# Writing out the pairs of a two-layer transformer kernel, moving one gate, and moving layer 0's first-pass mask from TensorE to VectorE

## The chip, the cores and the metric

The kernel runs on one NeuronCore of a Trainium2 chip. The metric is the device time of one execution in microseconds (us), median of several runs. All times of the trace are from one profiled execution, counted from the start of its span.

## What is computed

Two layers over x of shape 8 x 256 x 128 (2048 tokens of 128 features). Each layer normalises x and adds an attention and a mixture of eight experts to it:

```python
xn = _layernorm(x)
x = x + _L0_attn_ref(xn, ...) + _L0_ffn_ref(xn, ...)   # 16 heads of 8, window of 32 both ways; top 2 of 8 experts, gelu
xn = _layernorm(x)
x = x + _L1_attn_ref(xn, ...) + _L1_ffn_ref(xn, ...)   # 8 query heads, 2 key heads, causal; top 1 of 8 experts, relu
```

Layer 0's attention is banded: a query sees only keys at most 32 places away (`valid` in the reference sets the other scores to minus infinity before the softmax). The change concerns how that band is put on the scores from which the row maxima are taken.

## The kernel before

**Tiles and pairs.** The 8 sequences are handled as 4 pairs. Tokens are sorted by expert into tiles of 128 rows: 39 tiles in layer 0, 23 in layer 1. Pair 0 of each layer holds no tiles (the routing is worked out beside it); pairs 1 and 2 hold 15 tiles each in layer 0 and 8 in layer 1; pair 3 holds the rest, 9 and 7. Each engine has its own program, and in each one `loop` (L427) calls `pair` for pair 0, then puts pairs 1 and 2 into one hardware loop over a register, then writes out pair 3. So the jump back happens once a layer and engine, between pairs 1 and 2.

**One step of tiles** (`for t in range(tiles + 2)`). TensorE: `w1(t)` writes the hidden layer into HB (L1085), turns the rows of the next tile into XY in between (`turn_rows`, L1077), and adds the bias (L1088, 512 columns); a half-step of attention work; `turn_hidden(t-1)`, four transposes into AT (L1095); `w2(t-2)` into XY (helper line L825; its last matmul adds the bias, 128 columns); another half-step of attention work. ScalarE applies the activation and copies. VectorE's part of a tile is `gate` (L1530), which scales w2's output out of XY into `ys`; GpSimd then scatters it. `turn_rows` of a pair's first tile needs the gate of the previous pair's last tile, since both use XY.

**Attention work** is spread over the half-steps by `schedule`. A pair's units are:
- `A(b, u)`, first pass, 16 in layer 0 (b is the sequence of the pair, u two of the heads): TensorE writes scores into two banks of S (`max_scores`), VectorE reduces them to row maxima (`maxima`, L1489). S has four banks, so unit u waits for the maximum of unit u - 2. In layer 0 the scores of a unit are four matmuls of 160 columns, after two matmuls of the identity with the mask (320 columns, bfloat16), which put the band into the banks.
- `MT(b)`: after the last maximum of a sequence VectorE negates the maxima in two steps (L1501, L1503), TensorE turns them (L1008), VectorE copies them out, and a DMA puts them beside the queries.
- `B(b, j)`, second pass: scores again, the other way round, with the maxima subtracted by the matmul; ScalarE takes the exponentials (L779).
- `C(b, c)`: TensorE writes context and denominators into the one bank M, VectorE normalises (`normalise`: reciprocal L1515, multiply L1517). The next use of M waits for the multiply.
- `OUT(b)`: output projection into M (`attn_out`), added by VectorE (`add_attention`, L1446). `OUT(1)` is run at the start of the next pair, after `turn_rows(0)` and, in layer 0, the unit `A(0, 0)`.
- `P`, `VT`, `V`: projections of the next pair, and the values of this one (L1467, L960, L1479).

In layer 0 the units A(0,1) to A(1,7) fill the half-steps 2 to 17 of pairs 1 and 2, one each (half-step 10 is MT(0)); in pair 3 they reach half-step 19 of 22, and the second pass follows after the tiles. On VectorE `behind` moves each C one half-step later, so the last C of the spread half-steps stands in the first half of the last step (t = tiles + 1): C(1,0) in pairs 1 and 2 of layer 0, and in pairs 1 to 3 of layer 1. There VectorE's order is normalise, then gate. TensorE's order in layer 1 is C(1,0), w2 of the last tile, C(1,1), then the next pair.

Waits that matter: TensorE and VectorE execute their lists strictly in order; `y_done` is the gate's semaphore, `m_free` says that M may be written, `max_done` that a unit's maximum is out.

## Time and profile before

| what | value |
|---|---|
| median of 3 runs (lowest, highest) | 537.69 us (536.26, 538.14) |
| profiled execution: time, span | 535.69 us, 533.9 us |
| mean granted TensorE clock (1.00 is 2.4 GHz) | 0.912 |
| TensorE matmuls, busy share | 454.3 us, 85% |
| TensorE weight loads | 346.5 us, 65% |
| VectorE | 275.5 us, 52% |
| ScalarE | 219.7 us, 41% |
| GpSimd | 118.4 us, 22% |

The span is the profiled execution on the core; about 1.8 us of its own time lie around it. In the rows below PE is the matmuls of TensorE, PEld its weight loads (they overlap the matmuls), DVE is VectorE, ACT ScalarE, POOL GpSimd, SP the queue of most DMAs. A name like `S<-cb` gives output and input by the program's names, then partitions x elements and a count. "[x <-y]" is the engine's idle time before the instruction and what ended it; "issue" is time in which nothing that the profile shows was waited for. Matmuls are pipelined, so the time from one start to the next tells more than the length of a row.

### The profile page before, as it was taken

The numbers are of one execution on the slowest core, as the hardware profiler recorded it, in microseconds if no ns is written. First come the engines' busy times: TensorE is split into PE (matmuls) and PEld (weight loads), VectorE is DVE, ScalarE is ACT, GpSimd is POOL, SyncE is SP. The second block draws the span as 40 slices with busy tenths as digits, with TensorE's granted clock in tenths as the row PEclk, the third lists the DMA queues.
The fourth block names the chain that finished last, engine by engine and source line by source line (L and its number), as shares of the span: only waits on it lengthen the run. The fifth ranks groups of instructions, "written<-read, shape, count | busy, mean of one in ns | idle before, by whom it ended". The sixth has DMA issues, their size and how long they took to land.

```text
span 533.9 us, 11431 instructions
## 1 busy us (share of the span) xinstructions
PE 454.3 (85%) x4031; PEld 346.5 (65%) x4032; DVE 275.5 (52%) x658; ACT 219.7 (41%) x362; POOL 118.4 (22%) x132
## 2 busy tenths in 40 slices
PE   3729979799999699999799895499699979989982
PEld 2528857578777478677577674385477757667761
DVE  8776671454303455313444458667464466347254
ACT  6510035234586243587344456304125504532530
POOL 4006772012211112211112230065002111220220
PEclk9955679999999899999999997757999999999996
DMA  6659833201313101313200350698803430650005
GB/s 179 231 126 322 286 132 106 76 21 39 112 55 83 53 16 38 106 48 72 79 16 23 103 153 4 171 234 255 192 5 121 130 78 11 186 120 7 18 16 162
DMA packets 58471, 55.87 MB, mean 105 GB/s; under 512 B 7117, under 2 KB 49752, under 8 KB 58344
## 3 DMA queue, kind: packets, MB, share of 16 engines
q1 hardware_dynamic: 54904, 47.95, 32.5%
q0 software_dynamic: 3520, 7.27, 3.8%
q8 instruction: 34, 0.56, 0.4%
q14 instruction: 13, 0.11, 0.1%
HBM read 37.05 MB, written 21.87 MB: 110 GB/s over the span
## 4 chain that ended last, share of the span: by engine, by line
PE 74%; DVE 15%; issue 4%; ACT 4%; DMA 2%; SPq 1%; DVEq 0%; ACTq 0%; POOLq 0%
PE S L825 25%; PE M L825 10%; PE HB L1085 10%; PE XY L825 10%; PE AT L1095 5%; DVE vm L1515 3%; PE HB L1088 2%; PE XY L1077 1%; DVE cn L1515 1%; ACT pt L779 1%; PE S L829 1%; DMA ytr<-ytok 1%; PE M L1008 1%; PE M L934 1%; DVE pt L1201 1%
## 5 line engine op out<-in xcount | busy, mean ns | idle before, releaser
L643 POOL DMA_INDIRECT ytok<-tr x62 | 59.2, 955 | 312.3 <-DVE tr L1530 312.3
L825 PE MATMUL S<-cb 128*128 128x320 bf16 (+2 forms) x448 | 110.7, 300 | 10.3 <-ACT pt L779 2.6
L825 PE MATMUL S<-kst,qst 96*128 96x160 f32 (+2 forms) x384 | 85.2, 341 | 0.0
L1489 DVE TENSOR_REDUCE mx<-S 128x4 f32<-128x640 f32 x64 | 52.7, 824 | 42.6 <-PE S L825 42.5
L825 PEld LDWEIGHTS S<-cb 128*128 128x128 bf16 x448 | 39.8, 105 | 44.2 <-issue 17.0
L825 PEld LDWEIGHTS S<-kst,qst 96*128 96x128 f32 x384 | 66.2, 227 | 3.6
L1085 PE MATMUL HB<-wt,tr 128*128 x124 | 66.1, 615 | 1.7 <-ACT tr L761 0.9
L825 PE MATMUL XY<-wt,ah 128*128 x496 | 66.4, 277 | 0.1
L825 PE MATMUL S<-qst,kst 98*128 98x320 f32 (+1 forms) x192 | 65.6, 429 | 0.0
L825 PEld LDWEIGHTS XY<-wt,ah 128*128 128x128 f32 x496 | 60.2, 192 | 1.8 <-issue 1.4
L825 PE MATMUL M<-pt,vm 128*32 128x160 f32 (+2 forms) x768 | 46.4, 313 | 9.2 <-DVE cn L1517 7.0
L752 ACT ACTIVATE tr<-XY,gbt 128x128 f32<-128x128 f32 x39 | 17.9, 458 | 82.2 <-PE XY L1077 82.2
L779 ACT ACTIVATE pt<-S 128x640 f32<-128x640 f32 x64 | 41.9, 702 | 23.0 <-PE S L825 22.9
L1530 DVE TENSOR_SCALAR tr<-XY,tr 128x128 f32<-128x128 f32 x62 | 21.7, 349 | 53.5 <-PE XY L825 53.2
L825 PE MATMUL M<-pt,ones 128*32 128x160 f32 (+2 forms) x768 | 45.7, 310 | 0.0
L632 POOL DMA_INDIRECT xbuf<-tr,sl x32 | 32.5, 1014 | 44.1 <-DVE tr L1374 34.6
L761 ACT ACTIVATE tr<-HB 128x512 f32<-128x512 f32 x62 | 36.8, 593 | 10.5 <-PE HB L1088 10.4
L767 ACT ACTIVATE ah<-AT 128x512 f32<-128x512 f32 x54 | 32.3, 598 | 19.8 <-PE AT L1095 19.7
L825 PEld LDWEIGHTS S<-qst,kst 98*128 98x128 f32 x192 | 39.5, 206 | 1.4
L1515 DVE RECIPROCAL vm<-M 128x256 f32<-128x256 f32 x16 | 28.1, 1758 | 21.6 <-PE M L825 21.6
L1095 PE MATMUL AT<-cf,tr 128*128 128x128 f32 x248 | 37.7, 274 | 0.0
L825 PEld LDWEIGHTS M<-pt,vm 128*32 128x32 f32 x768 | 22.0, 110 | 18.0 <-DVE cn L1517 8.1
(239 smaller groups left out, 623.6 us busy)
## 6 DMA issues: line engine op xcount, KB each, us to landing
qst<-qd SPq DMA_DIRECT2D x24, 256.0 KB
wt<-in_L_ffn_W SPq DMA_DIRECT2D x16, 256.0 KB
wt<-in_L_ffn_w SPq DMA_DIRECT2D x16, 256.0 KB
tr<-xbuf SPq DMA_DIRECT2D x62, 65.0 KB, 2.6
kst<-kd SPq DMA_DIRECT2D x24, 128.0 KB
qst<-qd SPq DMA_DIRECT2D x96, 32.0 KB
ytr<-ytok SPq DMA_DIRECT2D x12, 256.0 KB, 4.5
xbuf<-in_c_dump SPq DMA_DIRECT2D x1, 2535.0 KB, 10.3
```

What stands on the lines that cost most here:

```text
L632: pool.indirect_dma_start(xbuf[n], bass.IndirectOffsetOnAxis(ap=sl[:, k, t:t + 1], axis=0), xs[n][k][:, t, :], None).then_inc(l.row_back[t ...
L643: pool.indirect_dma_start(ytok[n], bass.IndirectOffsetOnAxis(ap=xrow[:, k, P:P + 1].bitcast(I32), axis=0), ys[:, t % YSLOT, :], None).then ...
L752: act.activation(tx[:, t % 2, :], XT, ACT.Identity, scale=gbt[:, 0, bass.ds(tile, 1)], bias=gbt[:, 1, bass.ds(tile, 1)]).then_inc(l.x_in, 1)
L761: act.activation(a[:, t % 2, :], HB[:], func).then_inc(l.gelu_done, 1)
L767: act.activation(ah[:, t % 2, :], AT[:], ACT.Copy).then_inc(l.at_copied, 1)
L779: act.activation(pt[:, 2 * u * 2 * KW:2 * (u + 1) * 2 * KW].rearrange("p (t k) -> p t k", t=2), S[:, b2:b2 + 2, 0:2 * KW], ACT.Exp, scale= ...
L825: return mm_(o, w, x, start=start, stop=stop, skip_group_check=True)
L1085: mm_(HB[:], tx[:, t % 2, :], wt1[:, bass.ds(w, FF)], start=True, stop=False)
L1095: x_ = nc.tensor.transpose(AT[:, c * P:(c + 1) * P], a[:, t % 2, c * P:(c + 1) * P], ident)
L1489: V.tensor_reduce(mx[:, b, 2 * u:2 * u + 2, :].rearrange("p x t -> p t x"), S[:, b2:b2 + 2, 0:2 * KW].rearrange("p t (x k) -> p t x k", x= ...
L1515: V.reciprocal(rden[n][:, 0:SEQ], src[:, SEQ:2 * SEQ]).then_inc(l.rden_done, 1)
L1530: V.tensor_scalar(ys[:, t % YSLOT, :], YP, weight, None, ALU.mult).then_inc(l.y_done, 1)
```

## The change

Four edits:
1. `loop` calls `pair` four times with constants; there is no hardware loop.
2. In pairs with tiles (1 to 3) of layer 0, TensorE no longer writes the band in the first pass; the first score matmul of each bank starts the accumulation in its place.
3. There VectorE adds the band to the scores out of S into a new SBUF tile `masked` (two buffers), waits for that on a semaphore of its own, `band_done`, and takes the maxima from `masked`. S is released, as before, by `max_done`. Pair 0 keeps the matmuls.
4. In the last step of a pair with tiles, VectorE's gate stands ahead of the first half-step's attention work, not behind it. This applies to both layers.

```diff
@@ -297,6 +297,7 @@
         v1 = vmf[:, 3 * PTOK:3 * PTOK + 2 * 2 * 64].rearrange("p (b t d) -> p b t d", b=2, t=2)
         ones_ = sb("ones", [P, 32])
         ones32 = sb("ones32", [P, 4, 32])
+        masked = sb("masked", [P, 2, 2, 2, KW])
         mx = sb("mx", [P, 2, H0, 2])
         mm = sb("mm", [P, 2, 2, 2 * H0], F32R)
         mt = sb("mt", [P, 2, SEQ], F32R)
@@ -358,10 +359,10 @@
         s.yt_last = sem("yt_last_added")
 
         def layer_sems(n):
-            names = ("m_full m_free a_done max_done mneg_hi mneg_done b_done exp_done rden_done "
+            names = ("band_done m_full m_free a_done max_done mneg_hi mneg_done b_done exp_done rden_done "
                      "xt_done x_in w1_done gelu_done at_done at_copied w2_done y_done scatter_go").split()
             l = Names()
-            (l.m_full, l.m_free, l.a_done, l.max_done, l.mneg_hi, l.mneg_done, l.b_done,
+            (l.band_done, l.m_full, l.m_free, l.a_done, l.max_done, l.mneg_hi, l.mneg_done, l.b_done,
              l.exp_done, l.rden_done, l.xt_done, l.x_in, l.w1_done,
              l.gelu_done, l.at_done, l.at_copied, l.w2_done, l.y_done, l.scatter_go) = (sem(f"l{n}_{k}") for k in names)
             l.scattered = [sem(f"l{n}_scattered{k}") for k in range(2)]
@@ -426,10 +427,8 @@
 
         def loop(eng, n, body):
 
-            body(0, 0)
-            with eng.Fori(1, PAIRS - 1) as it:
-                body(it, STEP_TILES[n])
-            body(PAIRS - 1, LAST_TILES[n])
+            for it in range(PAIRS):
+                body(it, (0, STEP_TILES[n], STEP_TILES[n], LAST_TILES[n])[it])
 
         def place_of(it):
 
@@ -984,12 +983,13 @@
                             pe.wait_ge(s.stacked[b], STACKED[n] + 16 * STACK_LOADS[n] * (it + 1))
                         if n == 0:
                             for t in range(2):
-                                band = cb[:, CB["band"] + KW * t:CB["band"] + KW * (t + 1)].unsqueeze(1).broadcast_to([P, 2, KW])
-                                acc_(S[:, b2 + t, 0:2 * KW].rearrange("p (x k) -> p x k", x=2), identb, band, start=True)
+                                if not tiles:
+                                    band = cb[:, CB["band"] + KW * t:CB["band"] + KW * (t + 1)].unsqueeze(1).broadcast_to([P, 2, KW])
+                                    acc_(S[:, b2 + t, 0:2 * KW].rearrange("p (x k) -> p x k", x=2), identb, band, start=True)
                             for t in range(2):
                                 for x2 in range(2):
                                     x_ = acc_(S[:, b2 + t, x2 * KW:(x2 + 1) * KW], qst[0:KROWS, 2 * u + x2, q0 + t * P:q0 + (t + 1) * P],
-                                              kst[0:KROWS, u // 2, q0 + W0 * t:q0 + W0 * t + KW], stop=True)
+                                              kst[0:KROWS, u // 2, q0 + W0 * t:q0 + W0 * t + KW], start=bool(tiles) and x2 == 0, stop=True)
                         else:
                             for x2 in range(2):
                                 h = 2 * u + x2
@@ -1486,8 +1486,13 @@
                         dve.wait_ge(l.a_done, 2 * nu * it + b * nu + u + 1)
                         b2 = 2 * (u % 2)
                         if n == 0:
-                            V.tensor_reduce(mx[:, b, 2 * u:2 * u + 2, :].rearrange("p x t -> p t x"),
-                                            S[:, b2:b2 + 2, 0:2 * KW].rearrange("p t (x k) -> p t x k", x=2),
+                            seen = S[:, b2:b2 + 2, 0:2 * KW].rearrange("p t (x k) -> p t x k", x=2)
+                            if tiles:
+                                band = cb[:, CB["band"]:CB["band"] + 2 * KW].rearrange("p (t k) -> p t k", t=2)
+                                V.tensor_tensor(masked[:, u % 2], seen, band.unsqueeze(2).broadcast_to([P, 2, 2, KW]), ALU.add).then_inc(l.band_done, 1)
+                                dve.wait_ge(l.band_done, 2 * nu * (it - 1) + b * nu + u + 1)
+                                seen = masked[:, u % 2]
+                            V.tensor_reduce(mx[:, b, 2 * u:2 * u + 2, :].rearrange("p x t -> p t x"), seen,
                                             AX.X, ALU.max).then_inc(l.max_done, 1)
                         else:
                             V.tensor_reduce(mx[:, b, 2 * u:2 * u + 2, 0], S[:, b2:b2 + 2, 0:P], AX.X, ALU.max)
@@ -1566,10 +1571,12 @@
                                 split_biases(n)
                     else:
                         for t in range(tiles + 2):
+                            if t == tiles + 1:
+                                gate(t - 2)
                             attend(spread[2 * t])
                             if 1 <= t <= tiles and copies[t]:
                                 copy_hidden(t - 1)
-                            if t >= 2:
+                            if 2 <= t <= tiles:
                                 gate(t - 2)
                             attend(spread[2 * t + 1])
                         rest = spread[2 * (tiles + 2):-1]
```

## Rows read from the trace of the kernel before

**Rows 1.** The page's part 4: share of the chain that ended last, by engine.

```profile
PE 74%; DVE 15%; issue 4%; ACT 4%; DMA 2%; SPq 1%; DVEq 0%; ACTq 0%; POOLq 0%
```

**Rows 2.** The chain in time, pair 3 of layer 0: start us, us, what.

```profile
268.48 0.90 PE HB L1085 x2
270.39 0.45 PE AT L1095 x4
272.47 0.90 PE HB L1085 x2
273.47 0.22 PE HB L1088
```

**Rows 3.** The timeline there: start us, us, engine, line, operation, count, idle before.

```profile
269.54 0.43 PE L825 MATMUL S<-cb 128*128 128x320 bf16 x2
270.22 0.61 PE L1095 MATMUL AT<-cf,tr 128*128 128x128 f32 x4
270.42 0.82 DVE L1489 TENSOR_REDUCE mx<-S 128x4 f32<-128x640 f32 x1 [1.08 <-PE S L825]
```

**Rows 4.** VectorE's groups by form (busy us, mean ns); a timeline row.

```profile
L1530 DVE TENSOR_SCALAR tr<-XY,tr 128x128 f32<-128x128 f32 x62 | 21.7, 349 | 53.5 <-PE XY L825 53.2
L1257 DVE TENSOR_TENSOR braw<-braw,bsp 64x640 f32<-64x640 f32 x2 | 1.7, 830 | 0.1
...
294.87 1.55 DVE L1489 TENSOR_REDUCE mx<-S 128x4 f32<-128x640 f32 x2 [0.33 <-PE S L825]
```

**Rows 5.** Pair 3's last A units: timeline row of w1(8), then the chain.

```profile
290.79 1.06 PE L1085 MATMUL HB<-wt,tr 128*128 x2
...
298.50 0.19 DVE mm L1501
298.72 0.20 DVE mm L1503
299.06 0.38 PE M L1008 x2
```

**Rows 6.** Layer 0's boundaries: chain, pairs 1 to 2; timeline, 2 to 3.

```profile
174.86 1.77 DVE cn L1515
177.35 1.95 issue
186.17 1.12 PE HB L1085 x2
...
257.15 1.76 DVE L1515 RECIPROCAL cn<-M 128x256 f32<-128x256 f32 x1 [1.99 <-PE M L825]
261.10 1.12 PE L1085 MATMUL HB<-wt,tr 128*128 x2
264.98 1.12 PE L1085 MATMUL HB<-wt,tr 128*128 x2 [0.23 <-ACT tr L761]
```

**Rows 7.** DMA queues, 174 to 180 us: kind, packets, MB, share.

```profile
q8 instruction: 3, 0.05, 4.1%
```

**Rows 8.** Timeline of layer 1's boundary between pairs 1 and 2.

```profile
429.14 1.76 DVE L1515 RECIPROCAL vm<-M 128x256 f32<-128x256 f32 x1 [1.63 <-PE M L825]
430.00 0.22 PE L825 MATMUL XY<-bsp,hot 128*128 128x128 bf16 x1
431.41 0.64 PE L825 MATMUL M<-pt,vm 128*32 128x256 f32 x8 [1.19 <-DVE cn L1517]
432.85 0.33 PE L1077 MATMUL XY<-cf,tr 128*128 128x128 f32 x1
```

**Rows 9.** Layer 1's pair 0: timeline; a window (PEclk ahead of DMA share).

```profile
383.98 0.64 PE L825 MATMUL M<-pt,vm 128*32 128x256 f32 x8 [2.34 <-DVE cn L1517]
...
384.00:386.00 2.00, 2.00 (x33) 1.26 (x34) 0.00 (x0) 0.00 (x0) 0.00 (x0) 0.71 0.93 211
```

**Rows 10.** Timeline of the end.

```profile
527.36 1.47 DVE L1600 TENSOR_TENSOR base<-base,ytr 128x512 f32<-128x512 f32 x2 [0.27 <-DMA ytr<-ytok]
529.73 1.50 DVE L1600 TENSOR_TENSOR base<-base,ytr 128x512 f32<-128x512 f32 x2 [0.91 <-DMA ytr<-ytok]
```

## Prediction

> **What bounds the kernel now.** I read three views in this order. First the page's chain of waits [rows 1]: TensorE holds 74% of the path to the end, VectorE 15%. So a matmul taken out of a stretch where TensorE never rests should come off the end; an operation added to VectorE is free only while VectorE keeps up. Second the chain in order of time, inside one pair of layer 0 with tiles [rows 2]: one step of the expert tiles runs from one w1 (HB, L1085) to the next, 268.48 to 272.47, which is 3.99 us. It holds two score units A; the reader should see that the pieces of the chain between are TensorE's alone. Third the boundaries between pairs, where the chain leaves TensorE [rows 6, 8].
>
> **What the change does to the A units.** A unit is now two band matmuls (identity times mask, 320 columns) and four score matmuls (160 columns). The first band starts at 269.54 and the next user of TensorE at 270.22, so the unit is 0.68 [rows 3]; VectorE starts the maximum 0.20 after that user. The bands go in all units of pairs 1 to 3, that is 48.
>
> What one unit saves is not in the trace, since every A has its bands. Upper end: the bias matmul streams 512 columns of the same type in 0.22 [rows 2], so 2 x 320 columns take 0.27. Lower end: the first score's weight load hides behind the second band now, and if that load lies bare one band's time comes back: 0.13. I take 0.24: after w1's bias matmul (512 columns) a load still has cover, so 0.27; after w2's short last matmul (128 columns) about half of a 0.11 load lies bare (four transposes take 0.45, so 0.11 each [rows 2]), so 0.21.
>
> VectorE pays: an add of 640 elements per partition, a wait on its own semaphore, then the maximum from SBUF. No add of this form is in the trace: 0.83 by the add of 640 elements from SBUF [rows 4], 0.82 by the reduction of 640 from PSUM [rows 3]; I take 0.83. The maximum stays 0.82. The gap behind an own semaphore is 0.02 (298.50 + 0.19 to 298.72 [rows 5]). Two maxima in a row take 1.55, not 1.65, so a following instruction overlaps by 0.08 to 0.10 [rows 4]. A unit so holds VectorE for about 1.60 and its result is out after 1.68, against 0.82 now.
>
> **Does VectorE keep up in a step?** A step has two units and one gate (0.35 [rows 4]): 2 x 1.60 + 0.27 = 3.47 with overlap, 3.69 without. TensorE's step becomes 3.99 - 0.48 = 3.51. That is even. Laying it out from w1's start: first unit ready for VectorE at 1.83, done 3.51; gate at 3.43 to 3.78; second unit ready at 3.69, done at 5.38; next unit ready at 3.51 + 1.83 = 5.34. TensorE needs the first maximum only for the unit of the next step, at 4.73, and the gate's result for turn_rows one step later, with some 0.5 to spare. At 3.69 per step VectorE would fall back 0.18 a step, in runs of four and three such steps (schedule: steps 1 to 4 and 6 to 8), which those slacks about absorb. So the cover holds in pairs 1 and 2, where steps without A units follow: 15 units on the path each (the head unit sits in a wait), 15 x 0.24 = 3.6, twice, 7.2.
>
> **Pair 3 is different.** It has 9 tiles, and its last four units (steps 8 and 9) run with no tile left to space them. Already now the chain there goes through VectorE: the last maximum, two negations, then the turned maxima (L1008) at 299.06 [rows 5], which is 8.27 after w1 of tile 8 at 290.79. Worked forward from that w1 with 1.60 per unit and a gate of 0.27 ahead of the second and the fourth, VectorE starts the four at 1.80, 3.67, 5.27 and 7.14; the last is done at 8.82, and the turned maxima start at 8.82 + 0.46 for the negations + 0.14 = 9.42. That is 1.15 later, and all that follows on TensorE waits behind it. Before it 11 units save 2.64. Net 1.5. Sum of the A units: 8.7 less; by the ends 4.2 (0.13 a unit) and 9.9 (0.27).
>
> **Pairs written out.** At the jump back from pair 1 to pair 2 of layer 0 the gate is done and TensorE stays idle for 1.95 more with nothing to wait for [rows 6]. The next boundary is straight code. From the last reciprocal to w1 of tile 1 it takes 186.17 - 174.86 = 11.31 at the jump and 264.98 - 257.15 = 7.83 straight on [rows 6]. The difference, 3.5, is what I take away. In the 6 us around the jump three blocks of instructions were loaded [rows 7]. Below it could be worth 0 (if another cause made that wait). In layer 1 the same jump shows no gap: turn_rows starts right behind the context matmuls [rows 8], so nothing is gained there. Register arithmetic that becomes constants I count at 0, as the pairs' inner steps are TensorE's own.
>
> The Trainium skill, page "Runtime: NRT & Kernel Launch", section "Instruction fetch mechanics", says that instructions are prefetched in sequence in 16 KiB blocks and that a taken branch to a block not at hand must load it first; by that rule the 3.5 goes. The page "Advanced Engine Details and Errata", section "Control Flow Timing", puts a branch at about 51 to 108 ns; by that alone the jump would be worth 0.1 and the gain 3.4 smaller. The idle row speaks for the first, layer 1's row for the second.
>
> **Last gate first.** In the last step the gate waits for w2, and now stands ahead of the normalising of C(1,0) (reciprocal 1.76, multiply 0.42). In layer 1 w2's last matmul starts 0.86 after the reciprocal does now [rows 8]; the gate can start some 0.25 after that (0.05 for its 128 columns, 0.20 to VectorE [rows 3]), and the reciprocal follows 0.27 later: 1.37 later than now. Behind it TensorE waits to write C(1,1) into the same M (row at 431.41, idle 1.19 for the multiply), and everything after is queued behind that matmul: 1.37 on the path. TensorE's idle time grows from 1.19 to 2.56. In this profile a gap of 2.34 was followed by two us at a mean granted clock of 0.71 [rows 9], so 1.4 us of C(1,1) would take 0.5 longer; ends 0 and 1.4 (all of it at 1.2 GHz). I take 1.37 + 0.5 = 1.9, twice, 3.8. At the very end the gate's scatter leaves 1.0 earlier and the attention 1.9 later. Of the four final adds the first had 0.27 of idle time and the third waited 0.91 for loads [rows 10], which now come sooner: 1.9 - 0.3 - 0.9 = 0.7 more; ends 0 and 1.6.
>
> In layer 0 nothing on TensorE waits for C(1,0) but attn_out of the next pair, while turn_rows waits for the gate. Gate first frees turn_rows early, yet w1 now follows attn_out behind the later multiply: 1.37 + 1.76 + 0.44 + 0.45 (four matmuls, as the transposes of [rows 2]) + about 0.1 of hand-over = 4.1 after the old reciprocal's start, against 261.10 - 257.15 = 3.95 [rows 6]. That is 0.2 more with rounding up, at two boundaries 0.4; ends 0 and 1.
>
> **Sum.** -8.7 - 3.5 + 0.4 + 3.8 + 0.7 = -7.3. The profiled run took 535.69 (span 533.9, 1.8 around it), so 528.4 on its own scale; the median of the runs, 537.69, is 2.0 above it: 530.4.
>
> **Rivals.** (1) Weight loads bound the score matmuls, so a unit saves 0.13: 4.2 in place of 8.7, total -2.8, 534.9. For it: the loads are near as long as the matmuls; against: a load has a long matmul ahead in half the units. (2) The wait at the jump is not cured by straight code, as layer 1's lack of it suggests: -3.8, 533.9. (3) VectorE becomes the bound of the A steps and the kernel is slower. A step of 3.99 is reached when a unit holds VectorE for 1.86 (2 x 1.86 + 0.27); at 2.0 (an add from PSUM with a bf16 operand at 1.2, say) it is 4.27, 0.28 over, 14 steps in pairs 1 and 2, 3.9, and pair 3 pays 1.15 + 4 x 0.4 = 2.7: +6.6 - 3.5 + 4.9 = +8.0, 545.7. Against it: the two rows of 640 elements agree on 0.82 to 0.83. (4) The clock stays up in layer 1, the end absorbs the later attention, and units save 0.27: -7.3 - 1.2 - 1.0 - 0.7 = -10.2, 527.5.
>
> **How the numbers follow.** About 0.3% (1.6 us) is what a measurement of this kernel can tell from no change. Chances: forecast 0.52, (1) 0.15, (2) 0.12, (3) 0.07, (4) 0.14. The range goes from 524.5, below (4) by the 3 us that the register arithmetic and the boundaries of layer 0 could give together, to 537.0, above (1) with the ends of layer 1 added; (3) and mixtures of (1) and (2) lie outside. Faster 0.80 (forecast, (4), most of (1) and (2)), same 0.11, slower 0.09.
>
> **What would show it.** In the changed profile: A units of 0.41 to 0.47 on TensorE and steps near 3.5; pairs of add and reduce of 0.82 each with 0.02 between on VectorE, nearly full; turned maxima of pair 3 about 9.4 after w1 of tile 8; no idle "issue" of 2 us between pairs 1 and 2; the reciprocal at layer 1's boundaries behind the gate, TensorE idle about 2.6 there and a lower clock after it. Steps that stay at 3.9 or TensorE waiting for maxima inside pairs 1 and 2 would make me wrong.

## Result, and the profile after

The changed kernel takes 536.41 us (median of 20 runs, 530.41 to 539.49) against 537.84 for the one before (20 runs, 535.36 to 541.22). The ratio is 0.9956 with an interval of 0.9936 to 0.9976: 2.4 us faster by the ratio (1.4 by the medians), where 7.3 were forecast. The time lies in the range (524.5 to 537.0) and on the forecast side, but the gain is a third of the one worked out. The profiled run is one of the longer ones, 539.03 (span 537.2), at a low mean granted clock of 0.893; the ratio leaves such runs out.

Page of the kernel after: busy time by engine, then the chain by engine, then the groups of VectorE's new add and of the maximum behind it (busy us, mean ns).

```profile
PE 448.5 (83%) x3906; PEld 339.5 (63%) x3935; DVE 309.4 (58%) x706; ACT 220.3 (41%) x362; POOL 118.6 (22%) x132
...
PE 70%; DVE 19%; issue 3%; ACT 3%; SPq 2%; DMA 2%; POOL 1%; DVEq 0%; POOLq 0%
...
L1492 DVE TENSOR_TENSOR masked<-S,cb 128x640 f32<-128x640 f32 x48 | 39.4, 821 | 5.8 <-PE S L824 5.4
...
L1495 DVE TENSOR_REDUCE mx<-masked 128x4 f32<-128x640 f32 x48 | 39.4, 820 | 1.6
```

TensorE's share of the chain fell from 74% to 70%, VectorE's rose from 15% to 19% [rows 1]. The add costs 0.82, as its stand-ins did [rows 3, 4]. In the kernel after, line numbers on TensorE are one lower in the helper (L824) and five higher on VectorE (gate L1535, reciprocal L1520, multiply L1522).

The A units themselves came out as worked out. Chain in time of the kernel after, pair 1 of layer 0: start us, us, what.

```profile
109.77 0.41 PE S L824 x4
...
113.21 0.47 PE S L824 x4
...
114.62 0.30 PE XY L1077
114.92 0.45 issue
115.37 0.67 PE S L824 x4
```

Timeline of VectorE there: start us, us, engine, line, operation.

```profile
113.39 0.82 DVE L1495 TENSOR_REDUCE mx<-masked 128x4 f32<-128x640 f32 x1
114.13 0.34 DVE L1535 TENSOR_SCALAR tr<-XY,tr 128x128 f32<-128x128 f32 x1
114.39 0.81 DVE L1492 TENSOR_TENSOR masked<-S,cb 128x640 f32<-128x640 f32 x1
```

A unit is 0.41 or 0.47 in place of 0.68. But the second fence is where the gain leaks: VectorE works without a rest, the gate stands between a maximum and the next add, it ends at 114.47, and only then does turn_rows (L1077) run at 114.62, with 0.45 of idle TensorE behind it and a unit of 0.67.

This happens in one step of the pair, not in each. Counted from one w1 to the next, the steps from w1(2), w1(4), w1(6), w1(7) and w1(8) take 3.49 to 3.54 (3.98 to 3.99 before, 3.51 worked out), and VectorE's gate starts 0.06 to 0.07 ahead of w1(4), w1(7), w1(8) and w1(9) (0.08 in the layout). The step of the fences, from w1(3), takes 4.23 (3.99 before): its gate, the first of the pair, starts 0.62 behind w1. The step in which the maxima are turned, from w1(5), takes 3.71 (3.63 before), its gate 0.38 behind w1. VectorE's timeline shows why the first gate is late: before its first unit it copies the values out, and then three units stand ahead of that gate, from 109.36 to 114.13 without a rest.

```profile
106.93 1.66 DVE L1479 COPY vm<-S 128x32 f32<-128x32 f32 x16 [0.75 <-PE S L959]
109.36 0.82 DVE L1492 TENSOR_TENSOR masked<-S,cb 128x640 f32<-128x640 f32 x1 [0.77 <-PE S L824]
```

The next table sets the profiles side by side. Each stretch is read off the starts of w1 in the timeline: A1, A2: w1(1) to w1(11) of pairs 1 and 2, layer 0 (15 units on the path); b12, b23: layer 0, last w1 of a pair to w1(1) of the next; A3: w1(1) to w1(8) of pair 3; tail: w1(8) of pair 3 to the reciprocal of C(0,0); d12, d23: layer 1, last w1 of a pair to w1(0) of the next.

| kernel | A1 | A2 | A3 | tail | b12 | b23 | d12 | d23 |
|---|---|---|---|---|---|---|---|---|
| before | 37.97 | 38.10 | 25.81 | 21.60 | 23.77 | 20.30 | 19.55 | 19.38 |
| after | 35.59 | 35.48 | 25.59 | 22.61 | 22.25 | 22.32 | 21.56 | 20.64 |
| e1 pairs out | 38.09 | 37.69 | 25.86 | 21.64 | 20.19 | 20.30 | 19.27 | 19.27 |
| e2 mask only | 38.11 | 37.34 | 24.74 | 23.90 | 20.79 | 20.33 | 19.47 | 19.38 |
| e3 gate only | 39.56 | 38.17 | 26.37 | 21.56 | 24.56 | 22.32 | 22.20 | 22.24 |
| e4 after, kept busy | 35.21 | 35.29 | 24.79 | 22.59 | 21.04 | 21.06 | 22.23 | 20.64 |
| e5 after, gate back | 35.70 | 35.15 | 25.19 | 24.68 | 20.26 | 21.36 | 19.27 | 19.27 |
| e6 gate first in layer 0 | 35.59 | 35.56 | 25.20 | 24.71 | 22.40 | 22.16 | 19.27 | 19.27 |
| e7 e5, loads early | 35.58 | 34.58 | 23.88 | 24.91 | 20.82 | 22.53 | 19.34 | 19.40 |
| e8 e5, tail on TensorE | 35.50 | 35.07 | 24.68 | 21.61 | 20.16 | 20.17 | 19.27 | 19.27 |
| e9 after, tail on TensorE | 35.50 | 35.47 | 25.80 | 21.53 | 22.14 | 22.11 | 21.92 | 20.99 |
| e10 e8, half the mask | 36.09 | 36.33 | 24.82 | 21.62 | 21.32 | 20.20 | 19.27 | 19.27 |
| e11 e8, kept busy | 35.11 | 35.14 | 24.78 | 21.55 | 21.02 | 21.02 | 19.27 | 19.27 |
| e12 e5, tail filled | 35.29 | 35.19 | 25.19 | 22.61 | 20.26 | 21.52 | 19.27 | 19.27 |

The boundaries of layer 0 show the second leak. Chain of the kernel after, pairs 1 to 2.

```profile
176.16 0.35 DVE tr L1535
176.51 1.68 DVE cn L1520
...
179.74 1.82 PE HB L1085 x2
...
182.63 0.43 PE S L829
```

The 1.95 of issue at the jump [rows 6] is gone. But w1(0) takes 1.82 there, and one matmul of the projection (L829) 0.43, where e1 has 1.05 and 0.23 for them: TensorE runs at the lower clock. In the kernel before, w1(0) took 1.91 at this boundary, behind the rest at the jump, so a lower clock is not new here. One window from the last w1 of pair 2 to w1(1) of pair 3, before and after: us, busy us (count) of PE, PEld, DVE, ACT, POOL, then the granted clock, DMA share and GB/s.

```profile
244.70:265.00 20.30, 17.05 (x210) 12.99 (x209) 7.82 (x15) 10.04 (x14) 3.83 (x4) 1.00 0.25 69
```

and the kernel after:

```profile
240.60:262.90 22.30, 18.54 (x206) 13.84 (x208) 8.29 (x13) 10.01 (x14) 3.81 (x4) 0.90 0.23 63
```

The boundary is 2.0 longer: 1.5 of it is TensorE's busy time, which grew because the granted clock fell, 0.5 is idle time. The rests of TensorE ahead of the fall, which comes within the w1 at 257.82, are three short ones. Timeline of the kernel after, idle time in brackets:

```profile
254.63 0.30 PE L1077 MATMUL XY<-cf,tr 128*128 128x128 f32 x1 [0.54 <-DVE tr L1535]
256.66 0.71 PE L933 MATMUL M<-wo,cn 128*128 128x128 f32 x4 [1.25 <-DVE cn L1522]
257.82 1.39 PE L1085 MATMUL HB<-wt,tr 128*128 x2 [0.44 <-issue]
```

Layer 1's boundaries went as forecast. Timeline of the kernel after (the gate, the reciprocal, C(1,1) of pair 1, C(1,1) of pair 2), then two windows of two us from each C(1,1):

```profile
429.69 0.35 DVE L1535 TENSOR_SCALAR tr<-XY,tr 128x128 f32<-128x128 f32 x1 [2.75 <-PE XY L824]
429.95 1.75 DVE L1520 RECIPROCAL vm<-M 128x256 f32<-128x256 f32 x1
432.21 0.75 PE L824 MATMUL M<-pt,vm 128*32 128x256 f32 x8 [2.57 <-DVE cn L1522]
...
481.24 0.64 PE L824 MATMUL M<-pt,vm 128*32 128x256 f32 x8 [2.57 <-DVE cn L1522]
```

```profile
432.00:434.00 2.00, 1.79 (x25) 1.16 (x29) 0.16 (x1) 0.00 (x0) 0.00 (x0) 0.65 0.24 66
481.00:483.00 2.00, 1.76 (x35) 1.22 (x36) 0.37 (x2) 0.00 (x0) 0.00 (x0) 1.00 0.26 74
```

The rest of 1.19 [rows 8] became 2.57 (2.56 forecast). Behind one of the two the clock fell to 0.65, behind the other it did not. At the end the four final adds now run in one piece:

```profile
531.66 2.50 DVE L1607 TENSOR_TENSOR base<-base,ytr 128x512 f32<-128x512 f32 x4
```

### The profile page after: what moved, and what is told of

It is laid out like the page before. It is cut to its first block, busy times and chain, and to the rows that moved or that the text cites. A ratio compares the mean times of both kernels' runs of the same rounds, so it can differ in the third digit from the quotient of the medians.

```text
span 537.2 us, 10699 instructions
## 1 busy us (share of the span) xinstructions
PE 448.5 (83%) x3906; PEld 339.5 (63%) x3935; DVE 309.4 (58%) x706; ACT 220.3 (41%) x362; POOL 118.6 (22%) x132
## 4 chain that ended last, share of the span: by engine, by line
PE 70%; DVE 19%; issue 3%; ACT 3%; SPq 2%; DMA 2%; POOL 1%; DVEq 0%; POOLq 0%
PE S L824 22%; PE XY L824 10%; PE HB L1085 10%; PE M L824 10%; PE AT L1095 5%; DVE vm L1520 3%; PE XY L1077 1%; PE S L828 1%; DVE cn L1520 1%; PE HB L1088 1%; DVE cn L1522 1%; DMA ytr<-ytok 1%; DVE mx L1495 1%; DVE vm L1479 1%; PE M L1008 1%
## 5 line engine op out<-in xcount | busy, mean ns | idle before, releaser
L824 PE MATMUL S<-cb 128*128 128x320 bf16 (+2 forms) x352 | 90.8, 303 | 9.4 <-ACT pt L778 2.6
L824 PE MATMUL S<-kst,qst 96*128 96x160 f32 (+2 forms) x384 | 84.9, 340 | 2.9 <-issue 1.6
L824 PEld LDWEIGHTS S<-kst,qst 96*128 96x128 f32 x384 | 65.4, 226 | 8.5 <-issue 3.5
L1085 PE MATMUL HB<-wt,tr 128*128 x124 | 67.9, 630 | 1.5 <-issue 1.5
L824 PE MATMUL S<-qst,kst 98*128 98x320 f32 (+1 forms) x192 | 66.7, 435 | 0.0
L824 PE MATMUL XY<-wt,ah 128*128 x496 | 66.2, 276 | 0.0
L824 PEld LDWEIGHTS XY<-wt,ah 128*128 128x128 f32 x496 | 60.2, 192 | 1.4 <-issue 1.1
L824 PE MATMUL M<-pt,vm 128*32 128x160 f32 (+2 forms) x768 | 47.3, 318 | 13.1 <-DVE cn L1522 11.1
L824 PEld LDWEIGHTS S<-cb 128*128 128x128 bf16 x352 | 32.3, 108 | 38.9 <-issue 16.3
L1535 DVE TENSOR_SCALAR tr<-XY,tr 128x128 f32<-128x128 f32 x62 | 21.6, 348 | 56.8 <-PE XY L824 56.7
L824 PE MATMUL M<-pt,ones 128*32 128x160 f32 (+2 forms) x768 | 47.1, 318 | 0.0
L1492 DVE TENSOR_TENSOR masked<-S,cb 128x640 f32<-128x640 f32 x48 | 39.4, 821 | 5.8 <-PE S L824 5.4
L824 PEld LDWEIGHTS S<-qst,kst 98*128 98x128 f32 x192 | 40.3, 210 | 1.4
L1495 DVE TENSOR_REDUCE mx<-masked 128x4 f32<-128x640 f32 x48 | 39.4, 820 | 1.6
L1520 DVE RECIPROCAL vm<-M 128x256 f32<-128x256 f32 x16 | 28.1, 1756 | 19.7 <-PE M L824 19.7
```

What stands on the lines that cost most here:

```text
L824: return mm_(o, w, x, start=start, stop=stop, skip_group_check=True)
L1085: mm_(HB[:], tx[:, t % 2, :], wt1[:, bass.ds(w, FF)], start=True, stop=False)
L1492: V.tensor_tensor(masked[:, u % 2], seen, band.unsqueeze(2).broadcast_to([P, 2, 2, KW]), ALU.add).then_inc(l.band_done, 1)
L1495: V.tensor_reduce(mx[:, b, 2 * u:2 * u + 2, :].rearrange("p x t -> p t x"), seen, AX.X, ALU.max).then_inc(l.max_done, 1)
L1520: V.reciprocal(rden[n][:, 0:SEQ], src[:, SEQ:2 * SEQ]).then_inc(l.rden_done, 1)
L1535: V.tensor_scalar(ys[:, t % YSLOT, :], YP, weight, None, ALU.mult).then_inc(l.y_done, 1)
```

## Experiments

Twelve kernels. A difference of two ratios has an uncertainty of its own, worked out from both intervals; e1 to e4, e5 to e8 and e9 to e12 were each measured on another chip. The first theory after the result (T1): TensorE runs at the lower clock at the starts of layer 0's pairs. Its rival (T2): the mask on VectorE gives less than worked out.

**e1: pairs written out, alone** (the kernel before with this one edit).

```diff
-            body(0, 0)
-            with eng.Fori(1, PAIRS - 1) as it:
-                body(it, STEP_TILES[n])
-            body(PAIRS - 1, LAST_TILES[n])
+            for it in range(PAIRS):
+                body(it, (0, STEP_TILES[n], STEP_TILES[n], LAST_TILES[n])[it])
```

> The kernel before with its pairs written out and nothing else. If the wait at the jump of layer 0 was instruction loading (my step of 3.5 us), the time falls by about 3.5 us to a ratio of 0.9935, and the profile has no 2 us of idle issue time between pairs 1 and 2. If that wait had another cause, the ratio is 1.000 and the wait is still there. If constants in place of registers save time inside the pairs too, it falls by 4 to 5 us.

531.37 us, ratio 0.9864 (0.9818 to 0.9911): this edit by itself is worth more than the whole change. Chain of e1 at the boundary that was the jump:

```profile
179.16 0.35 DVE tr L1528
179.51 0.14 issue
179.65 0.30 PE XY L1075
...
182.56 0.23 PE S L828
```

turn_rows follows the gate by 0.14 in place of 1.95, and b12 falls by 3.58, as forecast (3.5). Windows over this boundary, the kernel before and then e1, columns as above:

```profile
162.40:186.17 23.77, 18.67 (x211) 13.92 (x209) 8.14 (x15) 10.06 (x14) 3.82 (x4) 0.93 0.23 63
164.57:184.76 20.19, 16.95 (x211) 12.95 (x209) 7.79 (x14) 10.05 (x14) 3.83 (x4) 1.00 0.23 67
```

Of the 3.58, TensorE's idle time is 1.86; the other 1.72 is busy time, saved because the clock, which fell behind the rest at the jump, stays at 1.00. The runs give more, 7.3 us by the ratio, with an interval from 4.8 to 9.8. The granted clock of e1's runs was 0.910 to 0.926, that of the runs of the kernel before 0.893 to 0.921.

**e2: the mask on VectorE, alone** (loop and old gate kept; the diff is that of the change in max_scores and maxima).

> The loop and the old place of the gate, with VectorE adding layer 0's mask in pairs 1 to 3. Theory 1 (the missing 5 us are a lower TensorE clock at the starts of layer 0's pairs): the A units give their 8.7 us, and the shorter head unit may cost a clock drop of 1 to 3 us at a boundary, so 6 to 9 us less, ratio 0.983 to 0.989. Theory 2 (VectorE or the score matmuls give less than worked out): 4 us or less, ratio 0.993 or more.

533.98, ratio 0.9922 (0.9889 to 0.9955), between the ranges of the two theories. The gain does not sit where it was put: A1 is unchanged. Most of it sits at the jump, although the loop is still there. Chain of e2 at the jump, and behind it the queue of instruction loads in the page of e2 (packets, MB, share):

```profile
176.38 0.35 DVE tr L1537
176.73 0.14 issue
176.86 0.30 PE XY L1079
```

```profile
q8 instruction: 25, 0.41, 0.3%
```

The wait of 1.95 is gone here too, and no instruction block is loaded in the window from 172 to 181 us, where the kernel before loaded three around its jump [rows 7]. From 172 to 250 us, most of pair 2, it loads none, the kernel before eight; over the whole run 25 against 34. So what the jump cost is the loading of code, and a loop body that is 32 matmuls shorter escaped it. The gains of these two edits therefore do not add: both remove the same wait. Nor are they independent in the A stretches: in the loop the mask leaves A1 at 38.11, with pairs written out (e5 below) it takes A1 from 38.09 to 35.70. On TensorE's chain over A1 the share of issue is 4.8% in e2 and 1.7% in e5; what in the loop makes that difference is not shown.

**e3: last gate first, alone** (in the loop).

```diff
                         for t in range(tiles + 2):
+                            if t == tiles + 1:
+                                gate(t - 2)
                             attend(spread[2 * t])
...
-                            if t >= 2:
+                            if 2 <= t <= tiles:
                                 gate(t - 2)
```

> The kernel before with only the last gate first. By my sum 3.8 + 0.7 us more in layer 1 and 0.4 in layer 0, so about 5 us more, ratio 1.009. Theory 1 adds a lower clock at one layer 0 boundary (2 to 3 us; the one with the jump has it already): ratio up to 1.015. A rival, that the early gate pays where turn_rows waits for it: ratio 1.003 or less.

543.78, ratio 1.0102 (1.0042 to 1.0162): 5.5 us slower. Its profile has a mean granted clock of 0.886 (0.912 before), so lengths in it are partly the clock's. Chain of e3 at the jump:

```profile
176.20 2.31 PE M L825 x64
...
179.69 0.36 DVE tr L1530
180.06 3.22 issue
183.28 0.45 PE XY L1077
```

The gate is done earlier, and the wait behind it grows from 1.95 to 3.22. Counted from the end of the context matmuls turn_rows starts 4.77 later (183.28 - 178.51), before the change 4.44 (179.30 - 174.86, the reciprocal's start [rows 6]): about the same, whenever the gate is done. So turn_rows waits for something that is not the gate. The transfers name it: in the kernel before a block of instructions lands at 177.39 and turn_rows starts 1.91 later, in e3 one lands at 181.35 and turn_rows starts 1.93 later. b23, d12 and d23 each grow by 2.0 to 2.9.

**e4: the changed kernel with TensorE kept busy at layer 0's pair starts.** Matmuls of 512 columns into HB, overwritten unread.

```diff
+                    def keep_busy(k):
+                        for _ in range(k):
+                            mm_(HB[:], identb, cb[:, 0:512], start=True, stop=True)
+
                     if tiles:
+                        if n == 0 and it >= 2:
+                            keep_busy(2)
                         turn_rows(0)
                     attend(head, it)
                     if tiles:
+                        if n == 0 and True:
+                            keep_busy(5)
                         attn_out(it - 1, 1)
```

> The changed kernel with idle matmuls of 512 bfloat16 columns (0.21 us each) into the free bank HB at the starts of layer 0's pairs: 2 ahead of turn_rows in pairs 2 and 3, 5 ahead of attn_out in pairs 1 to 3, so that TensorE doesn't rest there. Theory 1: the granted clock stays at 1.00 in the first 8 us of pairs 1, 2 and 3, and the time falls by 4 to 6 us against the changed kernel, to about 531, ratio 0.988. If the clock there isn't the cause, nothing is gained: ratio 0.995 to 0.997.

532.52, ratio 0.9887 (0.984 to 0.9934), 3.7 us below the changed kernel, with an uncertainty of 2.7. b12 and b23 fall from 22.25 and 22.32 to 21.04 and 21.06, with the granted clock at 1.00 over both, by work that only adds instructions. T1 holds for that much.

**e5: the changed kernel with the gate put back** (pairs written out and the mask).

> The changed kernel with the last gate put back behind the normalising, so pairs written out and VectorE's mask stay. T1 (last gate first cost what the other two edits gave: it moves VectorE's normalising and the turned tokens at every pair boundary, and TensorE's clock falls there): boundaries 1-2 and 2-3 of layer 0 back to about 20.3 us each, those of layer 1 to about 19.4, A stretches as in the changed kernel (35.5); ratio to the kernel before 0.980 to 0.985, some 528 to 530 us. T2 (VectorE's mask brings nothing once it has filled VectorE, and the boundaries pay for it): no better than pairs written out alone, 0.986 or more.

530.84, ratio 0.9853 (0.9801 to 0.9905). The boundaries return to 20.26 and 19.27 (b23 21.36). But against e1, 531.37, the mask brings 0.6 us, with an uncertainty of some 3.7, where 8.7 were forecast. Both T1 and T2 hold: the gate takes 5.5, with an uncertainty of 3.0, and the mask gives almost nothing. Its profile shows one reason in the tail of pair 3. Timeline row of the turned maxima in e5, and the windows around it:

```profile
291.82 0.59 PE L1008 MATMUL M<-cf,mm 128*32 128x128 f32 x2 [3.27 <-DVE mm L1508]
```

```profile
290.00:292.00 2.00, 0.18 (x2) 0.14 (x2) 1.57 (x4) 0.00 (x0) 0.96 (x1) 0.57 0.02 10
292.00:294.00 2.00, 2.00 (x11) 1.93 (x10) 0.41 (x1) 0.00 (x0) 0.00 (x0) 0.50 0.06 23
294.00:296.00 2.00, 2.00 (x10) 1.41 (x8) 1.60 (x7) 0.65 (x1) 0.59 (x1) 0.50 0.27 60
296.00:298.00 2.00, 2.00 (x10) 1.17 (x9) 0.32 (x2) 1.32 (x3) 0.36 (x1) 0.72 1.09 318
```

While VectorE masks the last units, TensorE has none of its own left and rests 3.27 us; then it runs at 1.2 GHz for about 5 us, through w2 of the last tile and the first B units. The rest of 3.27 stands in all profiles that leave this tail on VectorE and unfilled (after, e2, e4 to e7); the clock fell behind it in four of the six (tail 23.90 to 24.91 in the table) and held in two (22.6).

**e6: gate first in layer 0 only.**

> The changed kernel with the last gate first in layer 0 only; in layer 1 it stands behind the normalising again. If layer 1's two boundaries cost what the prediction worked out (3.8 us with 0.7 at the end), the ratio falls by 0.007 to 0.008 against the changed kernel: 0.987 to 0.989, and layer 1's boundaries measure about 19.4 us in place of 21.6 and 20.6. If the cost sits in layer 0 alone, it stays at 0.995 and only e5 gets better.

533.63, ratio 0.992 (0.9888 to 0.9953), above the 0.987 to 0.989 that layer 1's forecast price asked for. Between e5 and the changed kernel: by the ratios layer 0's two boundaries cost 3.6 us and layer 1's with the end 1.9, with uncertainties of 3.3 and 2.1. By the profiles each boundary of layer 0 costs 2.0 (22.2 to 22.4 against the 20.2 of a boundary that keeps its clock), and layer 1's 2.3 and 1.4. Layer 0, worked out at 0.2 each, is where the estimate was off. The 2.0 is a price where the clock falls, and it can fall without the gate first: with the mask on VectorE and the gate in its old place it fell at four of twelve boundaries (b23 of e5, e7 and e12, b12 of e10: 21.3 to 22.5). With the gate first it fell at all six (the kernel after, e6, e9: 22.1 to 22.4).

**e7: e5 with the register loads of the weight address ahead of w1.**

```diff
+                            if t + 1 < tiles:
+                                weights[t + 1] = weights_at(t + 1)
                             if t < tiles:
                                 w1(t)
-                            if t + 1 < tiles:
-                                weights[t + 1] = weights_at(t + 1)
```

> e5 with the register load of the next tile's weight address put ahead of w1, so it no longer stands behind the turning of the next tokens, which waits for the gate. Theory L (the 0.45 us of issue behind each such wait is this load, bare because TensorE's sequencer has no lead left): the A stretches of pairs 1 and 2 fall from 35.5 to about 34.2 us, and the whole by some 2 us against e5. Theory V (VectorE sets the pace of the step, 3.47 or more for two units and a gate): no change in the A stretches, within 0.3 us.

534.31, ratio 0.9939 (0.9906 to 0.9972), slower than e5. A1 is unchanged (35.58), A2 0.6 and A3 1.3 shorter, and the boundaries of layer 0 are 0.6 to 1.2 longer. Theory L falls for the whole, but not for the step that waits: the one from w1(3) falls from 4.23 to 3.71 in pair 1 and from 4.22 to 3.62 in pair 2, and its unit runs at 0.41 with no idle time ahead of it. In pair 1 the step from w1(1) takes that back, 3.85 against 3.28 in e5, at a mean granted clock of 0.65 against 1.00. At the boundaries TensorE's idle time grew (b12, clock 1.00 in both: 3.84 against 3.30); why is not shown.

**e8: e5 with the mask of pair 3's last four units left on TensorE.**

```diff
+                    def by_vector(b, u):
+                        return bool(tiles) and not (tiles == LAST_TILES[n] and b == 1 and u >= 4)
...
-                                if not tiles:
+                                if not by_vector(b, u):
...
-                            if tiles:
+                            if by_vector(b, u):
```

> e5 with the mask of pair 3's last four units of layer 0 left on TensorE. If VectorE's chain sets that tail, as the prediction put it (1.15 us), the turned maxima stand 8.2 to 8.4 us behind w1 of tile 8 again, and the stretch from that w1 to layer 1 is 1.0 us shorter than in e5. If what follows in pair 3 waits for something else, the stretch stays the same.

525.93, ratio 0.9777 (0.9734 to 0.982), 4.1 us below e5 by the ratios, with an uncertainty of 3.6. Timeline row of the turned maxima in e8, and the window around it:

```profile
286.53 0.38 PE L1011 MATMUL M<-cf,mm 128*32 128x128 f32 x2 [1.45 <-DVE mm L1514]
```

```profile
286.00:288.00 2.00, 1.47 (x13) 1.36 (x13) 0.77 (x3) 0.00 (x0) 0.53 (x1) 1.00 0.08 33
```

The rest is 1.45 again, the turned maxima stand 8.26 behind w1(8), the clock stays at 1.00, and the tail is 21.61 against e5's 24.68.

**e9: the changed kernel with the same edit of the tail.**

> The changed kernel, last gate first and all, but with the mask of pair 3's last four units of layer 0 left on TensorE. In the kernels so far whose mask is VectorE's to the end, TensorE rests 3.27 us ahead of the turned maxima, and the granted clock fell behind that rest in four of six profiles; with the mask on TensorE it rests 1.45 and it fell in none of four. If the tail costs 1.05 plus some 2 of clock in most runs whatever the gate does, this is 2.5 to 5 us below the changed kernel, ratio 0.987 to 0.991. If e8's gain came from the boundaries (its profile's stretch between pairs 2 and 3 was 1.2 shorter than e5's), it stays at 0.994 to 0.996.

533.08, ratio 0.9897 (0.9858 to 0.9937), 3.2 below the changed kernel, with an uncertainty of 2.4: the tail's price is there with the gate first as well, though the changed kernel's own profile kept its clock in the tail. Between e8 and e9 lies the gate alone, 6.5, with an uncertainty of 3.1.

**e10: e8 with VectorE's mask in units of even number only** (`u % 2 == 0 and` added in by_vector, and the count that band_done is waited for halved to match).

> e8 with VectorE's mask in the units of even number alone; the bands of the odd units are TensorE's again. Theory V (VectorE is full: two units and a gate take as long as TensorE's step, so the tokens' turning waits for the gate and TensorE loses its lead): half the units give more than half of the gain, the A stretches of pairs 1 and 2, 38.0 before and 35.3 with all, come to 35.6 to 36.3. Theory S (a unit saves only 0.17 whatever VectorE does): 36.7. In all it should be 1 us slower than e8, within its noise.

526.81, ratio 0.9805 (0.9764 to 0.9846). Groups of VectorE from 105 to 140 us, pair 1 of e10 (busy us, mean ns, idle before):

```profile
L1498 DVE TENSOR_TENSOR masked<-S,cb 128x640 f32<-128x640 f32 x7 | 5.8, 824 | 2.8 <-PE S L824 2.4
L1541 DVE TENSOR_SCALAR tr<-XY,tr 128x128 f32<-128x128 f32 x8 | 2.8, 347 | 2.3 <-PE XY L824 2.1
```

and of the kernel after:

```profile
L1492 DVE TENSOR_TENSOR masked<-S,cb 128x640 f32<-128x640 f32 x15 | 12.3, 822 | 0.9 <-PE S L824 0.8
L1535 DVE TENSOR_SCALAR tr<-XY,tr 128x128 f32<-128x128 f32 x8 | 2.8, 345 | 0.8 <-PE XY L824 0.8
```

Seven units on VectorE save 2.00 and 1.36 (A1, A2 against e1, whose pairs are written out too), 0.29 and 0.19 each, on the mean the 0.24 of the forecast. The other eight bring the saving to 2.59 and 2.62 (e8), 0.07 to 0.16 each. In e10 VectorE has 2.3 us of rest ahead of its gates, in the kernel after 0.8, and no gate of pair 1 is late: the step from w1(3) takes 3.76 like its neighbours, where e8 has 4.14 and 3.49. Theory V holds in this form: the unit was priced rightly, and a VectorE with so little rest cannot make good the late start of a pair before TensorE meets it.

**e11: e8 with e4's idle matmuls.**

> e8 with e4's idle matmuls at the starts of layer 0's pairs (two ahead of the turned tokens in pairs 2 and 3, five ahead of attn_out in pairs 1 to 3; their result is overwritten unread). If the clock still falls at these boundaries in part of e8's runs, the boundary 0 to 1 measures 7.4 in place of 8.6 and the whole gets 1 to 3 us faster, ratio 0.972 to 0.976. If without the gate first the boundaries keep their clock, the idle matmuls cost up to 0.5 us each: 0.978 to 0.981.

523.26, ratio 0.9723 (0.9684 to 0.9763), the fastest kernel here, 2.8% below the one before. Against e8 it is 2.9 us less by the ratios, with an uncertainty of 3.1. In the profiles the boundary from pair 0 to 1 takes 1.2 less (7.43 from pair 0's last reciprocal to w1(1), 8.62 in e8), and the other two 0.85 more, where e8's profile kept its clock. The 1.2 is not shown to be the idle matmuls' work: e10 and e12 have none there, and their profiles show 7.52.

**e12: e5 with the rest in the tail filled.** The mask stays on VectorE; twelve idle matmuls of 512 columns stand ahead of the turned maxima.

```diff
                             attend(spread[2 * t + 1])
+                            if n == 0 and tiles == LAST_TILES[n] and t == tiles:
+                                for _ in range(12):
+                                    mm_(HB[:], identb, cb[:, 0:512], start=True, stop=True)
```

> e5 (mask on VectorE to the end) with twelve idle matmuls of 512 columns ahead of the turned maxima of pair 3, layer 0, which fill 2.6 of TensorE's rest of 3.27 us; their result is overwritten unread. It keeps the direct price of VectorE's chain (turned maxima 9.3 behind w1 of tile 8) and takes away the rest that the clock fell after. If the clock was the larger part, this comes within 1.5 us of e8: 0.979 to 0.982, and the first reciprocal of C(0,0) stands 22.6 behind w1 of tile 8, as in the changed kernel's profile, not 24.7. If VectorE's chain alone was it, it stays with e5 at 0.985.

527.01, ratio 0.9788 (0.9745 to 0.9831): 3.5 us below e5 by the ratios, with an uncertainty of 3.6, by nothing but work that is thrown away. Timeline rows of e12:

```profile
289.18 2.77 PE L1169 MATMUL HB<-cb 128*128 128x512 bf16 x12
292.61 0.38 PE L1008 MATMUL M<-cf,mm 128*32 128x128 f32 x2 [0.66 <-DVE mm L1511]
```

The turned maxima stand where they stood, 9.33 behind w1(8), but the tail measures 22.61. So by the profiles the chain through VectorE costs 1.0 (22.61 against 21.61), and a fall of the clock behind TensorE's rest 2.1 more (24.68 against 22.61). That the filling kept the clock up rests on the timed runs: the kernel after and e4 show 22.6 without it.

## Why the prediction was wrong

Read through e1 and e5, the change is a sum of three ratios: pairs written out -7.3 us, the mask on top of that -0.6, the gate on top of both +5.5, with uncertainties of 2.5, 3.7 and 3.0. The prediction had -3.5, -8.7 and +4.9. The direction of each was right; the mask is the term that was mis-sized, by 8.1.

- **Unit of 0.24, 15 on the path, 3.6 in pairs 1 and 2: the price right, the cover wrong.** A units of 0.41 and 0.47, add and maximum of 0.82: as worked out. The step that failed is "the gate's result for turn_rows one step later, with some 0.5 to spare". In the steady steps it held: 3.49 to 3.54 a step, the gate 0.06 to 0.07 ahead of w1. What the layout left out is the start of a pair, where every step was taken as a full one. Step 1 has no w2 and takes TensorE 2.87 to 2.90 where the clock had not fallen before it (e4, e5, e8, e12), its two units take VectorE 3.2, and VectorE first copies the values out (1.66). So the first gate starts 0.62 behind w1(3), and that step takes 4.23 in place of 3.51; e7 puts 0.5 to 0.6 of this down to the register load that lies bare behind the wait. The step with the turned maxima takes 3.71, where 3.63 less 0.24 gives 3.39. A1 and A2 fell by 2.4 and 2.6 in place of 3.6, and e10 shows that it hangs on VectorE's load: with half the units no gate is late, and they give two thirds of the gain.
- **Pair 3, 1.15 later: the delay right, its consequence missed.** 9.33 against 9.42 for w1(8) to the turned maxima. But the delay is also a rest of TensorE of 3.27 in place of 1.45, and I counted no clock for it, though I did so in layer 1 from a rest of 2.34 [rows 9]. By the profiles the longer chain costs 1.0 and a fall of the clock 2.1 more; taking the mask of this tail back to TensorE gives 4.1 (e8) and 3.2 (e9), filling the rest 3.5 (e12), each with the uncertainty said there. Nor did the eleven units ahead of it save 2.64: A3 fell by 0.0 to 1.1 (1.9 in e7).
- **The jump, 3.5: the size right in the profile**, 23.77 to 20.19, **the reason half of it.** The difference of two boundaries took in a fall of the clock unseen: 1.86 of it is idle time, 1.72 the lower clock behind that rest. The Trainium skill, page "Runtime: NRT & Kernel Launch", section "Instruction fetch mechanics", has a taken branch wait for the block that it needs when that is not at hand. The trace agrees: the three blocks of [rows 7], the wait that ends 1.9 behind the landing of a block whether the gate is early (e3) or not, its absence in e2 with no block loaded there. The timed runs give twice the 3.5, 7.3 (4.8 to 9.8); what the rest is stays open.
- **Gate first in layer 0, 0.2 a boundary: wrong, 2.0 where the clock fell.** The step that failed is the sum of delays on the path at full clock ("0.2 more with rounding up"). Half a microsecond of idle time was missed and 1.5 of clock: with the gate ahead of the reciprocal TensorE's start lies in pieces with rests of 0.54, 1.25 and 0.44, and the granted clock is 0.90 over that boundary and 1.00 before. e6 shows it with layer 1 restored; e4 wins part of it back by idle work. The gate is not the only cause: with the old order and the mask the clock fell at four of twelve boundaries, with the gate first at six of six.
- **Gate first in layer 1, 1.9 a boundary, and the end, 0.7: about right.** The rest of 2.57 is the 2.56 forecast. The clock's 0.5 was a mean of cases that differ: in the kernel after 2.0 where it fell, 1.3 where it held. Over the four kernels with this order (after, e3, e4, e9) it fell at six of eight boundaries. The end was not told apart: from the last w1 to the end of the span it is 26.4 before, 27.1 after, 25.9 in e9.
- **Rivals.** (2), the wait not cured, is refuted by e1. (1), weight loads bare, by the steady steps, which fell by 0.44 to 0.50 for two units. (3), VectorE as the bound, is the one that came true in part, not by a dearer add (0.82) and not in the steady steps, but at the start of a pair and where the maxima are turned. Of (4), the clock stayed up at two of layer 1's eight boundaries.

The Trainium skill, page "TensorE: Matmul & The Clock Gate", section "HAM oscillation — how this bites in real kernels", tells of a kernel whose waits between bursts of matmuls each put the clock back to half, and advises to arrange work so that TensorE stays busy. e4 agrees with it, 3.7 us for idle work. Its case is a wait on transfers; at the boundary between pairs 2 and 3 of the kernel after no transfer was waited for, and the rests ahead of the fall were 0.54, 1.25 and 0.44.

Without the gate and with the tail's mask left on TensorE (e8) the change is worth 11.5 us, 525.93 against 537.45 for the kernel before on the same chip (ratio 0.9734 to 0.982).

## What to carry to other kernels

Moving work from a full engine to a half-empty one is priced by the stretch, not by the mean, and the first step of a stretch is laid out as well as the steady one: here the steady steps came out as worked out, and the late start of a pair and the turned maxima cost a third of the gain. When the moved work fills the other engine's step, try half of it first; here that half gave two thirds of the gain. Where the moved work ends in a serial tail, leave the tail's share where it was. And count each rest of TensorE that an edit makes or lengthens twice, once as time and once as a chance of half clock in what follows: a reorder on another engine that looks free can cost 2 us that way.

## What the runs showed that was not expected

- A loop's jump cost 1.95 us of waiting in the kernel before and 3.22 with an earlier gate, and in the kernel before 1.7 of lower clock behind it. It cost no wait when the loop's body was shorter (e2), with 25 instruction blocks loaded in place of 34.
- Behind one and the same rest of TensorE (3.27 us in the tail) the clock fell in four of six profiles; behind 2.56 to 2.57 in layer 1 at six of eight boundaries (the kernel after, e3, e4, e9). Behind 1.45 it held in all seven profiles with that rest (before, e1, e3, e8 to e11; tails of 21.53 to 21.64). Single profiles of this kernel thus differ by several us through the clock alone.
- Matmuls whose result nobody reads made the kernel faster: 3.7 us at the starts of pairs (e4, uncertainty 2.7). In the tail (e12) it was 3.5, within its uncertainty of 3.6.
